# One queue of loads, expert weights scaled on ScalarE, and one 512-element scan per pair: a change to an eight-core transformer-and-scan kernel

## The chip, the cores and the metric

One Trainium2 chip, eight cores. Each core works on one sequence of 512 tokens with 128 channels and exchanges nothing with the others. The metric is the device time in microseconds of the slowest core. TensorE (PE) multiplies, VectorE (DVE), ScalarE (ACT) and GpSimd (POOL) work element by element, SyncE (SP) only issues transfers.

## The reference

Four layers with residual sums, each behind a layer norm without weights, on x of shape (8, 512, 128):

```
x = x + attention(norm(x))   # 16 heads of 8, rotary, causal window of 64, softmax, projection
x = x + experts(norm(x))     # top 2 of 8 experts; silu(x W1) * (x W2), then W3, hidden size 256
x = x + scan(norm(x))        # h = exp(delta*A)*h + delta*x*B ; y = C.h + D*x ; 16 states per channel
x = x + experts(norm(x))
```

All arithmetic is f32 to the outside. The expert weights are used as a high part in f16 plus a remainder ("low") in f16, and so are the activations, three products for each.

## The kernel before, in words

Tokens lie in four tiles of 128 (index n or t). Every engine runs its own instruction stream; all streams are made from one list, SCHEDULE, of steps "name:index". Each engine takes from the list the steps in which it has a part, in list order, and executes them strictly in that order, so the list sets what stands behind what on each engine. Semaphores carry the data dependences.

The steps of the attention for tile n: xn (centre and scale on DVE, transpose on PE, copy on ACT), qkv (three f32 products on PE), rope (three DVE products), va (values copied by ACT), stack (q by DVE, k by POOL, high and low parts), tr (eight transposes on PE, one copy on ACT), m and red (scores and their maxima, PE then DVE), neg, q2, p and e (scores again, exponentials on ACT), v, yc, y, yt, out (sums, division, projection, residual). vz fills constant columns of the values on POOL. The statistics of tile 0 stand ahead of the list; stat:0 does those of tiles 1 to 3 together.

The expert weights come in twelve pieces of 128x512 (two experts' w1, w2 or w3 each). wh:k makes the high part of piece k on ACT (L663). wl:k makes the low part: pieces 0 to 2 on DVE in one instruction (L421); for pieces 3 to 11 POOL first scales the f32 weights in place (L592) and then subtracts (L594).

norm:3n is the bn_aggr on DVE, norm:3n+1 the inverse root on POOL (L603, L605), norm:3n+2 centre and scale on DVE (L438). enter:b turns 256 tokens into a block, route:b finds the experts. Blocks 0 and 1 are the first expert layer, 2 and 3 the second; up:n and down:n are the 32 pairs of block and expert. In up:n PE does twelve products of 256 columns (L924 to L926), ACT silu (L689), DVE the product with the other branch (L467); split:n makes the high part on ACT (L696) and the low one on POOL (L556); down:n is 12 short products on PE (L964 to L966) and two sums into X on DVE (L477).

The scan works in two halves of 256 tokens with eight pairs of channel groups each. decay:k is four selecting products on PE (L997) and two Exp of 256 on ACT (L745); drive:k four products on PE and one DVE product (L515); state:k two DVE scans of 128x256 (L527) and a POOL product (L566); gather:g sums the states of two pairs on PE (L1030); four buffers hold the POOL products, so state:k on POOL waits for an earlier gather. fill:k is two products on zeros that only keep PE busy.

ACT issues four loads (qkvT, small, idents, projT), SP the others in this order: X tile 0, ident, X tiles 1 to 3, masks, w1, w2, the scan's weights, w3. X lies in HBM token by token, so that each transfer has pieces of 512 bytes.

Of the kernel before, what the change touches and what calls it, by code (L numbers as in the profile page):

```python
# [100 lines left out]
v:6 v:7 casts:0 wl:10 yt:2 up:1 y:3 wh:11 out:2 split:0 split:1 up:2 gates:0 yt:3 down:0 up:3 out:3 split:2 down:1  # L101
norm:3 norm:4 up:4 down:2 split:3 norm:5 up:5 down:3 split:4 split:5 up:6 down:4 enter:1 wl:11 up:7 down:5 split:6
split:7 up:8 route:1 up:9 down:6 split:8 gates:1 up:10 down:7 split:9 split:10 norm:6 norm:7 up:11 down:8 split:11
up:12 norm:8 down:9 up:13 split:12 scan_in:0 down:10 delta_1:0 down:11 delta_2:0 up:14 parts:0 down:12 split:13
inputs_B:0 up:15 decay:0 drive:0 drive:1 split:14 down:13 state:0 state:1 decay:1 inputs_C:0 decay:2 split:15 drive:2
# [1090 lines left out]
```

## Time and profile before

| what | us |
|---|---|
| three runs of the kernel before | 168.65, 177.99, 167.07 (median 168.65) |
| the profiled execution, own time | 167.72 |
| its span, slowest core (core 2) | 165.3 |
| spans of the eight cores | 162.4 to 165.3 |
| PE busy over the span of core 2 | 137.2 |
| DVE, POOL, ACT busy | 124.9, 96.9, 88.9 |

The span runs from the first to the last instruction of a core; 2.4 us of the execution's own time lie around it. All rows below are of core 2 unless a row says otherwise. Busy time says how much work an engine has; who sets the end is read from the chain of waits, stage by stage.

### The profile page before, as it was taken

Reading aid. Unit: us, or ns where it says so; the run is one execution under the profiler, and the core shown is the slowest. Engines: PE = TensorE matmul, PEld = TensorE weight load, DVE = VectorE, ACT = ScalarE, POOL = GpSimd, SP = SyncE. Lnnn points to the kernel's source line nnn. Section 1 sums busy time; section 2 is a strip of 40 time slices with the busy share of each in tenths; the row PEclk is TensorE's granted clock in tenths of the full one; section 3 lists DMA queues with packets and bytes.
Section 4 is the critical chain, followed back from the end, with each engine's and each line's share of the span. In section 5 each row is a group of like instructions: output and inputs, shape, how many; then the busy total and the mean of one; then the engine's idle time right before and its main releaser. Section 6 shows DMA issues by size and latency. Waiting matters only on the chain.

```text
span 164.7 us, 4420 instructions; the slowest of 8 cores (162.4 to 165.3 us)
## 1 busy us (share of the span) xinstructions
PE 137.9 (84%) x1672; PEld 101.5 (62%) x1673; DVE 124.8 (76%) x340; ACT 88.9 (54%) x180; POOL 97.0 (59%) x100
## 2 busy tenths in 40 slices
PE   7838997988999699999976975397787999999962
PEld 2424663664568598889865653154354778988951
DVE  3288598977657588598688999959999968786651
ACT  3013159686388356654899546435563544655540
POOL 2277111499999868959213986065436958455580
PEclk9975599999999999999999999879999999999999
DMA  3899300000000000000000000000000000001001
GB/s 111 259 307 335 144 4 2 4 4 0 4 8 0 4 0 0 4 2 4 0 0 0 4 0 0 0 6 2 0 0 0 4 0 0 4 7 31 0 0 32
DMA packets 2916, 5.29 MB, mean 32 GB/s; under 512 B 400, under 2 KB 2384, under 8 KB 2512
## 3 DMA queue, kind: packets, MB, share of 16 engines
q1 hardware_dynamic: 2320, 4.65, 8.8%
...
## 4 chain that ended last, share of the span: by engine, by line
PE 38%; POOL 26%; DVE 16%; ACT 8%; issue 7%; DMA 4%; SPq 0%; DVEq 0%; POOLq 0%; ACTq 0%
POOL w_w L592 8%; PE bank L924 5%; PE bank L926 5%; PE bank L925 5%; POOL m_hl L556 5%; POOL s_hc L566 4%; DVE s_hst L527 4%; DMA X<-x_dram 4%; PE bank L964 3%; DVE a_mx L380 3%; PE bank L966 3%; PE bank L965 3%; PE bank L997 3%; PE bank L1030 2%; POOL w_w3l L594 2%
## 5 line engine op out<-in xcount | busy, mean ns | idle before, releaser
L556 POOL TENSOR_TENSOR m_hl<-m_hf,m_hh 128x512 f16<-128x512 f32 x32 | 36.8, 1161 | 25.5 <-ACT m_hh L696 25.2
L467 DVE TENSOR_TENSOR m_hf<-m_su,bank 128x512 f32<-128x512 f32 x32 | 21.8, 682 | 12.5 <-ACT m_su L689 4.9
L689 ACT ACTIVATE m_su<-bank 128x512 f32<-128x512 f32 x32 | 19.1, 596 | 20.5 <-PE bank L926 20.3
L566 POOL TENSOR_TENSOR s_hc<-s_hst,s_Crep 128x512 f32<-128x512 f32 x16 | 20.2, 1273 | 15.0 <-DVE s_hst L527 14.7
L964 PE MATMUL bank<-w_w3h,m_hh 128*128 128x128 f16 x128 | 23.1, 219 | 3.1 <-DVE X L477 1.6
L997 PE MATMUL bank<-s_parts,k_sel 128*128 128x256 f16 x128 | 17.5, 276 | 8.4 <-DVE s_parts L508 3.5
L966 PE MATMUL bank<-w_w3h,m_hl 128*128 128x128 f16 x128 | 23.1, 219 | 0.0
L965 PE MATMUL bank<-w_w3l,m_hh 128*128 128x128 f16 x128 | 23.1, 219 | 0.0
L696 ACT CAST m_hh<-m_hf 128x512 f16<-128x512 f32 x32 | 19.5, 614 | 6.1 <-DVE m_hf L467 6.1
L477 DVE SCALAR_TENSOR_TENSOR X<-bank,m_gate,X 128x128 f32<-128x128 f32 x64 | 19.4, 344 | 3.3 <-PE bank L966 3.0
L745 ACT ACTIVATE s_abar<-bank,k_small 128x256 f32<-128x256 f32 x32 | 13.4, 471 | 13.1 <-PE bank L997 13.0
L997 PEld LDWEIGHTS bank<-s_parts,k_sel 128*128 128x128 f16 x128 | 11.4, 99 | 14.2 <-issue 5.3
L924 PE MATMUL bank<-m_xh,w_w1h 128*128 128x256 f16 x64 | 17.4, 273 | 1.4 <-ACT m_su L689 1.3
L924 PE MATMUL bank<-m_xh,w_w2h 128*128 128x256 f16 x64 | 17.5, 273 | 0.4 <-DVE m_hf L467 0.4
L926 PE MATMUL bank<-m_xh,w_w2l 128*128 128x256 f16 x64 | 17.4, 273 | 0.0
L925 PE MATMUL bank<-m_xl,w_w2h 128*128 128x256 f16 x64 | 17.4, 273 | 0.0
L926 PE MATMUL bank<-m_xh,w_w1l 128*128 128x256 f16 x64 | 17.4, 272 | 0.0
L925 PE MATMUL bank<-m_xl,w_w1h 128*128 128x256 f16 x64 | 17.4, 272 | 0.0
L964 PEld LDWEIGHTS bank<-w_w3h,m_hh 128*128 128x128 f16 x128 | 12.5, 98 | 5.5 <-POOL m_hl L556 3.7
L592 POOL TENSOR_SCALAR w_w<-w_w 128x512 f32<-128x512 f32 x9 | 13.5, 1495 | 0.8
L965 PEld LDWEIGHTS bank<-w_w3l,m_hh 128*128 128x128 f16 x128 | 12.5, 98 | 0.2
L966 PEld LDWEIGHTS bank<-w_w3h,m_hl 128*128 128x128 f16 x128 | 12.5, 98 | 0.0
...
## 6 DMA issues: line engine op xcount, KB each, us to landing
...
k_sel<-sel_dram SPq DMA_DIRECT2D x1, 512.0 KB, 10.3
...
w_qkvT<-qkvT_dram ACTq DMA_DIRECT2D x1, 192.0 KB, 3.1
X<-x_dram SPq DMA_DIRECT2D x1, 192.0 KB, 5.8
...
w_BC<-BC_dram SPq DMA_DIRECT2D x1, 128.0 KB, 10.7
...
```

The source lines that it names most:

```text
L467: dve.tensor_tensor(hf[:, n % 2, :], su[:, n % 2, :], v, ALU.mult).then_inc(h_ready, 1)
L556: pool.tensor_tensor(hl[:, n % 4].rearrange("p c t -> p (c t)"), hf[:, n % 2, :], hh[:, n % 4].rearrange("p c t -> p (c t)"), ALU.subtract ...
L566: pool.tensor_tensor(hc[:, k % 4], hst[:, p], Crep[:, s, :].unsqueeze(1).broadcast_to([P, 2, HT]), ALU.mult).then_inc(hc_ready, 1)
L592: pool.tensor_scalar(w, w, W_UP[n], None, ALU.mult).then_inc(w_scaled, 1)
L696: act.copy(hh[:, n % 4].rearrange("p c t -> p (c t)"), hf[:, n % 2, :]).then_inc(hh_ready, 1)
L924: pe.matmul(out, wh, xh[:, b, :], start=True, stop=False)
L925: pe.matmul(out, wh, xl[:, b, :], start=False, stop=False)
L926: return pe.matmul(out, wl, xh[:, b, :], start=False, stop=True)
L964: pe.matmul(out, hh[:, slot, c, tok], W["w3h"][:, e, c, :], start=(c == 0), stop=False)
L965: pe.matmul(out, hh[:, slot, c, tok], W["w3l"][:, e, c, :], start=False, stop=False)
L966: ins = pe.matmul(out, hl[:, slot, c, tok], W["w3h"][:, e, c, :], start=False, stop=(c == HC - 1))
L997: ins = pe.matmul(bank[:, j, :], K["sel"][:, g * P:(g + 1) * P], parts[:, s, part, low, :], start=(low == 0), stop=(low == 1))
```

## The change

- ACT issues no load any more. SP issues all, in this order: X tile 0; "first" (qkvT, ident and the small constants as one tensor, 594 f32 a partition, 297 KB); X tile 1; X tiles 2 and 3; "second" (masks, the two 16-bit identities and projT, 512 f32 a partition, 256 KB); w1; w2; the scan's weights; w3. X and the output lie in HBM partition by partition, so that a partition's tokens are one piece.
- The statistics of tile 1 are a step of their own (stat:1), those of tiles 2 and 3 another (stat:2), each with its own load semaphore and its own inverse root on POOL.
- Pieces 3 to 11 of the expert weights are scaled in place by ACT, right behind the high part in wh:k; POOL only subtracts.
- In the first half of the scan, one DVE scan of 512 elements takes both groups of a pair. The first decay of the second group is 0.0, set once on POOL at the start, and ACT's Exp of that group writes 255 elements from the second on.
- The whole list SCHEDULE is another one. Among the moves: rope:0 stands behind xn:1 and its statistics; wh:0 ahead of xn:2; tr:3 ahead of p:2, v:2 and v:3; norm:0 behind red:7; gather:1 and inputs_B:1 ahead of decay:8, gather:2 behind decay:10; fill:1 from the front of the first expert layer to behind scan_out:1.

```diff
-SMALL = sum(width for _, width in SMALLS)
+FIRSTS = (("qkvT", 3 * C), ("ident", P), *SMALLS)
+SECONDS = (("mask_q", P), ("mask_k", P), ("ident_bf", P // 2), ("ident16", P // 2), ("projT", C))
+FIRST, SECOND = (sum(width for _, width in members) for members in (FIRSTS, SECONDS))
-xn:0 qkv:0 va:0 stat:0 rope:0 xn:1 qkv:1 stack:0 tr:0 xn:2 rope:1 m:0 va:1 va:2 qkv:2 vz:0 xn:3 m:1 stack:1 tr:1 red:0
-rope:2 red:1 qkv:3 wh:0 wh:1 neg:0 stack:2 e:0 q2:0 m:2 va:3 red:2 rope:3 red:3 neg:1 tr:2 p:0 m:3 p:1 wl:0 wl:1 q2:1
-red:4 stack:3 m:4 yc:0 e:1 wh:2 v:0 v:1 wh:3 wd:0 p:2 e:2 wh:4 e:3 wl:2 m:5 wh:5 wh:6 y:0 p:3 red:5 yc:1 neg:2 yt:0
...
-v:2 v:3 tr:3 out:0 y:1 m:6 q2:2 wh:7 wl:3 wl:4 wl:5 wh:8 yt:1 red:6 p:4 out:1 wh:9 wl:6 norm:0 e:4 m:7 e:5 v:4 red:7
-neg:3 p:5 e:6 q2:3 norm:1 fill:0 fill:1 norm:2 p:6 yc:2 v:5 wl:7 enter:0 p:7 e:7 y:2 wl:8 wl:9 route:0 wh:10 up:0 yc:3
...
-down:14 drive:3 decay:3 gather:0 state:2 state:3 decay:4 down:15 norm:9 norm:10 drive:4 drive:5 norm:11 decay:5
-decay:6 scan_in:1 state:4 state:5 delta_1:1 drive:6 decay:7 drive:7 delta_2:1 parts:1 state:6 state:7 decay:8
-inputs_B:1 gather:1 gather:2 decay:9 drive:8 drive:9 state:8 state:9 decay:10 inputs_C:1 gather:3 scan_out:0
-scan_sum:0 norm:12 decay:11 drive:10 drive:11 decay:12 decay:13 norm:13 norm:14 state:10 state:11 enter:2 gather:4
...
+xn:0 stat:1 qkv:0 stat:2 xn:1 qkv:1 rope:0 va:0 stack:0 tr:0 wh:0 vz:0 xn:2 va:1 rope:1 m:0 qkv:2 xn:3 m:1 va:2
+stack:1 red:0 rope:2 tr:1 qkv:3 red:1 neg:0 stack:2 q2:0 m:2 wh:1 tr:2 red:2 p:0 rope:3 e:0 red:3 e:1 m:3 wl:0 p:1
+neg:1 stack:3 wl:1 v:0 va:3 wh:2 m:4 q2:1 wh:3 wh:4 yc:0 e:2 v:1 red:4 tr:3 p:2 y:0 m:5 yt:0 red:5 e:3 p:3 neg:2 wl:2
+m:6 wl:3 wh:5 wh:6 wl:4 q2:2 v:2 v:3 wd:0 yc:1 p:4 red:6 out:0 e:4 y:1 wh:7 casts:0 m:7 yt:1 wh:8 e:5 wh:9 wl:5 wl:6
+p:5 wl:7 wl:8 red:7 out:1 neg:3 wh:10 norm:0 norm:1 q2:3 v:4 v:5 yc:2 norm:2 e:6 fill:0 p:6 y:2 enter:0 p:7 v:6
...
+gather:1 state:6 state:7 inputs_C:1 decay:8 decay:9 drive:8 drive:9 state:8 state:9 decay:10 gather:2 scan_sum:0
+gather:3 decay:11 scan_out:0 norm:12 decay:12 drive:10 drive:11 decay:13 norm:13 gather:4 norm:14 state:10 state:11
...
+scan_sum:1 split:21 gather:7 down:18 scan_out:1 fill:1 norm:15 norm:16 down:19 norm:17 up:22 down:20 enter:3 up:23
+down:21 split:22 route:3 up:24 split:23 split:24 down:22 up:25 down:23 gates:3 up:26 split:25 split:26 down:24 up:27
...
+STATS = ((0,), (1,), (2, 3))
-                dve.wait_ge(x_rest, 16)
-                for t in range(1, NT):
+                dve.wait_ge((x_second, x_rest)[k - 1], 16)
+                for t in STATS[k]:
                     dve.bn_stats(ast[:, t, :], X[:, t, :]).then_inc(stats_ready, 1)
-                dve.wait_ge(stats_ready, NT)
-                for t in range(1, NT):
+                dve.wait_ge(stats_ready, STATS[k][-1] + 1)
+                for t in STATS[k]:
                     ins = dve.bn_aggr(amv[:, t, :], ast[:, t, :])
                 ins.then_inc(amv_ready, 1)
 
             def center(n):
 
-                dve.wait_ge(arstd_ready, min(n, 1) + 1)
+                dve.wait_ge(arstd_ready, min(n, 2) + 1)
...
+                if s == 0:
+                    if k == 0:
+                        dve.wait_ge(breaks_made, 1)
+                    dve.tensor_tensor_scan(hst[:, p].rearrange("p j t -> p (j t)"), abar[:, p].rearrange("p j t -> p (j t)"),
+                                           psX[k % 2].rearrange("p j t -> p (j t)"), 0.0, ALU.mult, ALU.add).then_inc(state_ready, 1)
+                    return
                 for j in range(2):
-                    before = 0.0 if s == 0 else hst[:, p, j, HT - 1:HT]
+                    before = hst[:, p, j, HT - 1:HT]
...
-                those = slice(0, 1) if k == 0 else slice(1, NT)
+                those = slice(STATS[k][0], STATS[k][-1] + 1)
...
-                    pool.wait_ge(w_high, k + 1)
-                    pool.tensor_scalar(w, w, W_UP[n], None, ALU.mult).then_inc(w_scaled, 1)
...
+            pool.memset(abar[:, :, 1, 0:1], 0.0).then_inc(breaks_made, 1)
...
+                if k not in LOW_ON_VECTOR:
+                    act.mul(w, w, W_UP[n]).then_inc(w_scaled, 1)
...
-                    ins = act.activation(abar[:, p, j, :], psE[:, j, :], ACT.Exp, scale=W["A"][:, g:g + 1])
+                    first = int(k < PAIRS and j == 1)
+                    ins = act.activation(abar[:, p, j, first:], psE[:, j, first:], ACT.Exp, scale=W["A"][:, g:g + 1])
-            for name in ("qkvT", "small", "idents", "projT"):
-                load(name)
...
-            sp.dma_start(X[:, 0:1, :], xin[:, 0:1, :]).then_inc(x_first, 16)
-            load("ident")
-            sp.dma_start(X[:, 1:NT, :], xin[:, 1:NT, :]).then_inc(x_rest, 16)
-            for group in ("masks", "w1", "w2", "s", "w3"):
+            sp.dma_start(X[:, 0:1, :], x_in[:, 0:1, :]).then_inc(x_first, 16)
+            load("first")
+            sp.dma_start(X[:, 1:2, :], x_in[:, 1:2, :]).then_inc(x_second, 16)
+            sp.dma_start(X[:, 2:NT, :], x_in[:, 2:NT, :]).then_inc(x_rest, 16)
+            for group in ("second", "w1", "w2", "s", "w3"):
...
-            "ident": ("ident",), "qkvT": ("qkvT",), "small": ("small",), "idents": ("idents",), "masks": ("masks",),
-            "projT": ("projT",), "w1": ("w1",), "w2": ("w2",), "w3": ("w3",), "s": ("xd", "BC", "sel", "selT"),
+            "first": ("first",), "second": ("second",), "w1": ("w1",), "w2": ("w2",), "w3": ("w3",), "s": ("xd", "BC", "sel", "selT"),
...
-    maps = [{"x_dram": np.ascontiguousarray(a["L0_attn_a_x"][c]), **shared} for c in range(CORES)]
+    maps = [{"x_dram": np.ascontiguousarray(a["L0_attn_a_x"][c].reshape(NT, P, C).transpose(1, 0, 2)), **shared}
+            for c in range(CORES)]
```

The list's other lines are re-ordered in the same manner. The new low-part step waits for w_scaled, which ACT now raises.

## Rows read from the trace of the kernel before

**Rows 1.** Spans and granted clock of two cores (the cores view).

```profile
core 2: 165.3 us, clock 0.953
core 7: 163.2 us, clock 0.969
```

**Rows 2.** The chain that ended last, core 2, 30 to 57 us: start, us, what.

```profile
31.51 1.52 POOL w_w L592
...
42.70 0.20 POOL m_spread L603
...
54.97 1.12 POOL m_hl L556
```

**Rows 3.** Groups of instructions by line, whole span of core 2: busy, mean ns | idle before.

```profile
L592 POOL TENSOR_SCALAR w_w<-w_w 128x512 f32<-128x512 f32 x9 | 13.4, 1494 | 0.8
L594 POOL TENSOR_TENSOR w_w1l<-w_w,w_w1h 128x512 f16<-128x512 f32 x3 | 3.5, 1155 | 0.2
L663 ACT ACTIVATE w_w1h<-w_w 128x512 f16<-128x512 f32 x4 | 2.5, 632 | 0.0
L362 DVE TENSOR_TENSOR a_rot<-a_rot_cos,a_rot_sin 128x256 f32<-128x256 f32 x4 | 1.7, 416 | 0.0
L515 DVE TENSOR_TENSOR bank<-bank,s_Brep 128x512 f32<-128x512 f32 x16 | 10.3, 686 | 2.1 <-PE bank L997 1.9 <-DVE m_xl L445 0.2
```

**Rows 4.** Stages of core 2: busy us (x count) of PE, PEld, DVE, ACT, POOL; PEclk, DMA share, GB/s.

```profile
8.00:20.00 12.00, 7.66 (x42) 5.31 (x43) 8.95 (x24) 2.10 (x5) 6.36 (x8) 0.58 0.88 296
20.00:57.00 37.00, 32.72 (x660) 21.26 (x659) 28.20 (x76) 24.86 (x50) 26.69 (x24) 1.00 0.01 3
```

**Rows 5.** DMA issues of core 2: KB each, us from issue to landing.

```profile
X<-x_dram SPq DMA_DIRECT2D x1, 192.0 KB, 6.5
```

**Rows 6.** DVE of core 2 in order of time: start, us, op, idle before.

```profile
8.16 0.68 DVE L330 BATCH_NORM_STATS2 a_st<-X 128x6 f32<-128x128 f32 x3 [2.51 <-DMA X<-x_dram]
...
10.52 0.76 DVE L341 TENSOR_SCALAR a_xn<-X,a_mv,a_rstd 128x128 f32<-128x128 f32 x1 [0.63 <-POOL a_rstd L575]
...
12.30 2.72 DVE L341 TENSOR_SCALAR a_xn<-X,a_mv,a_rstd 128x128 f32<-128x128 f32 x1
...
41.31 0.25 DVE L432 BATCH_NORM_AGGREGATE m_mv<-m_st 128x2 f32<-128x6 f32 x2
...
110.31 1.30 DVE L515 TENSOR_TENSOR bank<-bank,s_Brep 128x512 f32<-128x512 f32 x2 [1.86 <-PE bank L997]
```

**Rows 7.** PE of core 2 in order of time.

```profile
11.33 0.48 PE L787 MATMUL psT<-k_ident,a_xn 128*128 128x128 f32 x1 [3.41 <-DVE a_xn L341]
...
35.52 0.23 PE L816 MATMUL bank<-k_idents,a_qs 128*128 128x128 f16 x1
...
48.19 0.27 PE L924 MATMUL bank<-m_xh,w_w1h 128*128 128x256 f16 x1
...
56.13 0.23 PE L964 MATMUL bank<-w_w3h,m_hh 128*128 128x128 f16 x1 [1.39 <-POOL m_hl L556]
...
105.80 1.01 PE L997 MATMUL bank<-s_parts,k_sel 128*128 128x256 f16 x4 [3.46 <-DVE s_parts L508]
```

**Rows 8.** DVE of core 7 in order of time.

```profile
6.08 0.68 DVE L330 BATCH_NORM_STATS2 a_st<-X 128x6 f32<-128x128 f32 x3 [0.60 <-DMA X<-x_dram]
...
8.75 0.33 DVE L341 TENSOR_SCALAR a_xn<-X,a_mv,a_rstd 128x128 f32<-128x128 f32 x1
```

**Rows 9.** PE of core 7: its first expert product.

```profile
44.98 0.27 PE L924 MATMUL bank<-m_xh,w_w1h 128*128 128x256 f16 x1
```

**Rows 10.** Loads of w1, w2, w3 on SP, core 2: issue ns, first and last start; landing.

```profile
L1059 SPq DMA_DIRECT2D w_w<-w_dram x3: 432/432/609, 2.6 to 7.1; - x3
...
DMA to landing us min/median/max: 10.1/12.1/13.4
```

**Rows 11.** ACT of core 2: the copy of tile 2's transpose.

```profile
16.04 0.27 ACT L636 COPY a_xnT<-psT 128x128 f32<-128x128 f32 x1
```

**Rows 12.** POOL of core 2: the constant columns of the values.

```profile
12.35 2.60 POOL L617 MEMSET a_v<- 128x2944 f32 x1
```

More of the change, by code:

```diff
@@ L101 @@
[L101 to L105, printed above, removed]
@@ new lines @@
+wl:10 wl:11 up:4 down:2 split:3 split:4 out:3 norm:3 up:5 down:3 norm:4 norm:5 up:6 split:5 down:4 enter:1 up:7
+split:6 split:7 down:5 up:8 route:1 down:6 up:9 down:7 norm:6 split:8 split:9 up:10 gates:1 up:11 norm:7 split:10
+down:8 norm:8 up:12 down:9 split:11 split:12 scan_in:0 up:13 down:10 delta_1:0 down:11 delta_2:0 up:14 parts:0
+split:13 inputs_B:0 down:12 up:15 decay:0 split:14 drive:0 drive:1 down:13 decay:1 inputs_C:0 state:0 state:1 decay:2
+drive:2 split:15 down:14 drive:3 state:2 state:3 decay:3 gather:0 down:15 norm:9 decay:4 drive:4 norm:10 drive:5
@@ new lines @@
+decay:5 norm:11 state:4 state:5 scan_in:1 delta_1:1 drive:6 decay:6 drive:7 delta_2:1 decay:7 inputs_B:1 parts:1
+gather:1 state:6 state:7 inputs_C:1 decay:8 decay:9 drive:8 drive:9 state:8 state:9 decay:10 gather:2 scan_sum:0
+gather:3 decay:11 scan_out:0 norm:12 decay:12 drive:10 drive:11 decay:13 norm:13 gather:4 norm:14 state:10 state:11
+enter:2 decay:14 drive:12 drive:13 state:12 state:13 decay:15 up:16 route:2 gather:5 up:17 split:16 split:17 drive:14
+drive:15 up:18 gates:2 split:18 state:14 up:19 split:19 down:16 state:15 gather:6 up:20 down:17 up:21 split:20
@@ L350, in rope @@
                 if n == 0:
-                    dve.wait_ge(*loaded["small"])
+                    dve.wait_ge(*loaded["first"])
                 dve.wait_ge(qkv_up, n + 1)
@@ L886, in turned_back @@
                 for r in range(HG):
[L887 removed]
+                    last = pe.transpose(psO[:, r * P:(r + 1) * P], yc[:, r * P:(r + 1) * P], K["ident"])
                 last.then_inc(yo_up, 1)
@@ L1158, in upper, with pairs @@
         return (np.ascontiguousarray(x.astype(f)).view(np.uint32) >> 16).astype(np.uint16)
+    def pairs(x):
+        return np.ascontiguousarray(x.reshape(P, -1)).view(f)
     return {
-        "ident": np.eye(P, dtype=f), "idents": np.stack([upper(np.eye(P)), np.eye(P, dtype=np.float16).view(np.uint16)], 1),
-        "masks": upper(np.stack([np.where(m, 0, NEG) for m in (mask_q, mask_k)], 1)),
+        "ident": np.eye(P, dtype=f), "ident_bf": pairs(upper(np.eye(P))), "ident16": pairs(np.eye(P, dtype=np.float16)),
+        "mask_q": pairs(upper(np.where(mask_q, 0, NEG))), "mask_k": pairs(upper(np.where(mask_k, 0, NEG))),
         "cos": np.cos(ang).astype(f), "sin": np.sin(ang).astype(f), "nsin": (-np.sin(ang)).astype(f),
@@ L1185 @@
     lay.update(constants())
-    lay["small"] = np.concatenate([lay.pop(n).reshape(P, width) for n, width in SMALLS], 1).astype(np.float32)
+    for whole, members in (("first", FIRSTS), ("second", SECONDS)):
+        lay[whole] = np.concatenate([lay.pop(n).reshape(P, width) for n, width in members], 1, dtype=np.float32)
     shared = {n + "_dram": np.ascontiguousarray(v) for n, v in lay.items()}
-    maps = [{"x_dram": np.ascontiguousarray(a["L0_attn_a_x"][c]), **shared} for c in range(CORES)]
+    maps = [{"x_dram": np.ascontiguousarray(a["L0_attn_a_x"][c].reshape(NT, P, C).transpose(1, 0, 2)), **shared}
+            for c in range(CORES)]
     arrays = maps[0]
@@ L1191 @@
     dram = {n[:-5]: nc.dram_tensor(n, v.shape, mybir.dt.from_np(v.dtype), kind="ExternalInput").ap() for n, v in arrays.items()}
-    out = nc.dram_tensor("out_dram", (T, C), F32, kind="ExternalOutput").ap()
+    out = nc.dram_tensor("out_dram", (P, NT, C), F32, kind="ExternalOutput").ap()
     build(nc, dram["x"], out, dram)
     r = run_bass_kernel_spmd(nc, maps, core_ids=list(range(CORES)))
-    return np.stack([r.results[c]["out_dram"] for c in range(CORES)])
+    return np.stack([r.results[c]["out_dram"].transpose(1, 0, 2).reshape(T, C) for c in range(CORES)])
```

69 lines of the change are left out of this document (29 added, 40 removed).

## The prediction

> **What bounds the kernel now.** First the spans of the cores: they differ by 2 us, and the metric takes the slowest, so I compare core 2 with core 7 [rows 1]. Then the chain of waits, the groups by line for durations, the stages, and each engine in order of time where an edit touches it.
>
> In the chain the reader should see one unbroken run on GpSimd. From 31.51 us it alternates scalings of 1.5 us and subtractions of 1.16 us, eight pairs up to 54.97, broken only by the root of the first layer norm at 42.70; then comes the remainder of expert 0 [rows 2], for which PE idled 1.39 us before down:0 at 56.13 [rows 7]. The nine scalings are 13.4 us of GpSimd [rows 3], but that is not the prize: PE has 32.7 us of work in the 37 from 20 to 57 [rows 4]. The 4.3 left are a ceiling on what this stretch can give while the same PE work stands in it, at full clock already.
>
> At the start core 2 sits until X's last tiles are there: 192 KB took 6.5 us from the issue [rows 5], and DVE, after 2.51 us of waiting, took the statistics at 8.16. Only behind them came rope:0 and xn:1, at 10.52 [rows 6]. PE transposed tile 1 at 11.33 after 3.41 us of idling [rows 7], so the product that rope:0 needs had been ready since about 7.9. The granted clock over 8 to 20 us is 0.58 of 2.4 GHz, so mostly the lower level of 1.2 [rows 4]. Core 7 is a natural experiment: its X was there early, the statistics came at 6.08, xn:1 at 8.75 [rows 8] and its first expert product at 44.98 [rows 9] against 48.19 [rows 7]. So 2.1 us at X are 3.2 us at the expert layer, and 2.1 of span [rows 1].
>
> **Part by part, against the profiled execution's own time of 167.7** (165.3 of span and 2.4 around it; 0.9 under the median of 168.65).
>
> *Loads.* Ahead of X's last tiles stand 64 + 297 + 64 KB on one queue; before, 64 + 64 KB stood there and 361 KB of ScalarE's were under way beside them. I expect "first" at about 5 us and X's last part at 6 to 7. PE's first transpose, which needs "first", stands behind products on zeros up to about 6, so up to there a later landing is free; each us beyond costs one. Then rope:0 starts at 8 and xn:1 at about 7.5. Core 7's rope:0 too had to wait for PE until 8, so a core like it gains less than 1; the metric gains what the late cores lose. Bounds: 0 if X lands at 8 again; 4.5 if X is early and PE also keeps the upper clock (7.66 us of PE work between 8 and 20 at a mean of 0.58 would take 3 us less [rows 4], of which DVE, 8.95 busy there, lets part through). I take -2.6, between core 7's 2.1 and 3.2. "Second" has to be there for tr:0 at about 10.7. Its 256 KB at the 296 GB/s of 8 to 20 us [rows 4] are 0.9 us behind X, so it costs nothing even if X comes at 8.
>
> *wh:0 ahead of xn:2.* A new wait: ScalarE stands at wh:0 until w1 is in, and behind it are the copy for xn:2 and the values of tile 1, and so PE's qkv:2 and m. The first of the weight loads was issued at 2.6 and took 10.1, so w1 was in at 12.7 [rows 10]; about the same bytes stand ahead of it now. tr:0's copy ends near 12.5, so the wait is some 0.2, and the copy for xn:2 comes at about 13.4 instead of 16.04 [rows 11]. This lies inside the 2.6.
>
> *vz beside xn:2.* The memset of 2.60 us on GpSimd [rows 12] and xn:2 on DVE, 2.72 us for what takes 0.33 in core 7's xn:1 [rows 6, 8], end together. Both still stand right behind stack:0, so this 2.4 us stays. The Trainium skill, page "SBUF — State Buffer", section "Who interferes with whom", says that VectorE in its two-port modes and GpSimd lock each other out of a shared port pair for a whole instruction, while ScalarE never waits there; the trace agrees, with the 2.72. By it the nine scalings that leave GpSimd free DVE as well, an estimate of up to 1 us more than my sum.
>
> *Scaling on ScalarE.* GpSimd drops nine instructions of 1.5 us, ScalarE gains nine. The nearest row is the high part's 0.63 [rows 3], of which some 0.1 overlaps the next: nine are about 4.9 us. ScalarE is busy 24.9 of the 37 us [rows 4], so it has room (67% becomes 80%, over 85 if the stretch shrinks), but a wh is now a block of 1.1 us ahead of an exponential: cost 1.0 (bounds 0 and 2.4, four blocks in the way in part). On the gain side two delays end. The root at 42.70 [rows 2] started 1.15 us after its statistics, ready at 41.55 [rows 6], because it stood behind a subtraction. And PE's 1.39 before down:0 ends [rows 7]. Together -2.5 (bounds -0.6, if PE's own order or DVE is next at once, and -3.4 with 0.9 for piece 11's scaling inside the expert layer). Next late is the chain of attention steps between PE, DVE and ScalarE.
>
> *The list.* tr:3 ran at 35.52 behind v:2 and v:3 [rows 7], though its stack was done before GpSimd's scaling at 31.51 [rows 2]. Ahead of them it brings m:6 and what follows sooner. With the 2.5 this has to stay under the 4.3. I take -1.0 (0 to -1.8). norm:0 now stands behind red:7, which works against it.
>
> *Second half of the scan.* PE waited 3.46 us at decay:8 for the parts, with gather:1 and inputs_B:1 queued behind [rows 7]; afterwards DVE waited 1.86 for drive:8 [rows 6]. Now those two run inside the 3.46. DVE is busy nearly throughout on either side, so its 1.86 is what can be had: -1.6 (0 to -1.9).
>
> *One scan of 512.* Joining saves the fixed part. Two products of 256 against one of 512, 2x416 against 686 ns, put that at 0.15 a pair [rows 3], or 1.2 us for eight; fixed parts overlap in a row of instructions, so I take a third: -0.4 (0 to -1.2). The Exp of 255 elements and the small memset are nothing. fill:1 moves equal PE work from one busy stretch to another: 0.
>
> Sum: -2.6 -2.5 +1.0 -1.0 -1.6 -0.4 = -7.1, so 160.6 us, 4.8% under the median.
>
> **Rivals.** *PE takes it back.* For: PE is busy 88% of 20 to 57. Then only core 7's 2.1 and the 1.39 at down:0 stay, less 0.4 for ScalarE: 167.7 - 3.1 = 164.6. *The clock holds.* With PE's gap at the start closed, the upper clock stays: loads -4.5, GpSimd -3.2, list -1.8, scan -2.3, ScalarE +0.6: 156.5. Against: core 7, whose gap was short, still lost 0.031 of 163.2 us, which is 10 us at the lower level against 15.5 on core 2 [rows 1]. *X lands no earlier,* since all eight cores load at once: loads 0, the rest -4.5: 163.2. *ScalarE is held by w1.* If the loads interleave so that w1 lands with the last of them, 7.1 + 13.4 = 20.5 [rows 10], the copy for xn:2 comes at 21.1 instead of 16.04, and those 5.1 become 6.2 at the expert layer, going by core 7's extra 1.1. With the rest's -4.5 that is 169.4, slower than before; it decides from w1 at about 19.7. Against: w1 at 12.7.
>
> The Trainium skill, "DMA: Bandwidth & Descriptors", section "Queues, rings and completion order", says that each DMA engine takes turns between the queues that have work. By it X's last 192 KB also waited on ScalarE's loads, and 681 KB up to its end become 553; the trace bears this out so far as those 192 KB took 6.5 us. Scaled by bytes, the landing moves from 8.1 to about 7, and the loads would be worth 1.2 to 2, an estimate, so some 161.6 in all.
>
> **How the numbers follow.** The forecast of 160.6 (158 to 163) has 0.48; PE takes it back 0.22; the clock holds 0.12; X no earlier 0.10; ScalarE held by w1 0.04; several small losses at once, 165 to 168, 0.04. The range 156.0 to 165.5 leaves out the last two and parts of the second and third. No change that a measurement can tell is within 2% of 168.65, so 165.3 to 172.0. Nearly all of the first four cases, 0.92, lies below; I leave 0.05 of it to the inside: faster 0.87, same 0.10, slower 0.03.
>
> **What the profile after would show.** X's last statistics by 7 us and xn:1 by 8; the first score products at 13 to 14 us; the copy for xn:2 near 13.4, with no long wait for w1; the low subtractions on GpSimd with idle time between them; the first expert product near 42 and down:0 within 7 us of it; ScalarE busy over 75% in between; no wait over 1 us of DVE at drive:8; scans of about 1.2 us in the first half. I am wrong if ScalarE heads the chain in the attention, if PE's clock stays low past 20 us, or if the expert layer starts early and the end does not come early.

## The result, and the profile after

The changed kernel takes 162.34 us in the median of six runs (161.31 to 174.41), the kernel before 168.32 (167.07 to 177.99) in as many: a ratio of 0.966 [0.961, 0.971], so 6.0 us less. The forecast was 160.6 with a range of 156.0 to 165.5. The time lies inside it, 1.7 above the forecast. Ratios and intervals are of fast executions alone: one like the 174.41, in which four cores had a clock of 0.80 to 0.87, is left out, and so is the profiled one, 1.6% above the fastest. The stages show where the 1.7 comes from: one of them went the other way.

The profiled execution took 163.84 us; its mean clock of 0.974 lies among those of four others (0.972 to 0.981). Spans and granted clock of three cores (the cores view):

```profile
core 2: 159.5 us, clock 0.979
core 5: 161.0 us, clock 0.968
core 7: 158.2 us, clock 0.962
```

Core 2 went from 165.3 to 159.5, core 7 from 163.2 to 158.2 [rows 1]. To find where, I take events that both kernels have from the timeline of the engines: the first row maximum of the attention (red:0 on DVE), the silu of up:0, up:8 and up:15, the first scan of the second half, and the end.

| stretch of core 2, us | before | after | difference |
|---|---|---|---|
| start to first maximum | 17.86 | 15.12 | -2.74 |
| attention, to the silu of up:0 | 32.50 | 33.63 | +1.13 |
| up:0 to up:8 | 17.93 | 16.36 | -1.57 |
| up:8 to up:15 | 18.05 | 17.78 | -0.27 |
| up:15 to the first scan of the second half | 25.17 | 22.93 | -2.24 |
| from there to the end | 53.79 | 53.68 | -0.11 |
| span | 165.3 | 159.5 | -5.8 |

The last -0.11 is peculiar to core 2. It is one of two cores (with core 5) that lose 1.0 us there to a collision of DVE with GpSimd, shown under h1; the other six go from 53.2 to 54.2 us before to 52.6 to 52.8 after.

**The chain of waits** shows what the change did to the bound. The shares of the chain by engine from the page, after (core 5) and then before (core 2):

```profile
PE 46%; DVE 30%; issue 8%; ACT 6%; POOL 3%; DMA 3%; SPq 1%; DVEq 0%; POOLq 0%; ACTq 0%
```

```profile
PE 37%; POOL 26%; DVE 16%; ACT 8%; issue 6%; DMA 4%; SPq 0%; DVEq 0%; POOLq 0%; ACTq 0%
```

The run of eight pairs on GpSimd [rows 2] is gone; its 23 points went to PE and DVE. Whether the freed 13.4 us of GpSimd are a gain hangs on how much shorter that other chain is.

**The start.** DVE and ACT of core 2 in order of time (start, us, operation, idle before); they answer to [rows 6] and [rows 11]:

```profile
6.94 0.49 DVE L336 BATCH_NORM_STATS2 a_st<-X 128x6 f32<-128x128 f32 x2 [1.62 <-DMA X<-x_dram]
7.62 0.32 DVE L347 TENSOR_SCALAR a_xn<-X,a_mv,a_rstd 128x128 f32<-128x128 f32 x1
10.42 2.71 DVE L347 TENSOR_SCALAR a_xn<-X,a_mv,a_rstd 128x128 f32<-128x128 f32 x1
```

```profile
12.12 0.63 ACT L665 ACTIVATE w_w1h<-w_w 128x512 f16<-128x512 f32 x1
13.55 0.27 ACT L638 COPY a_xnT<-psT 128x128 f32<-128x128 f32 x1 [0.80 <-PE psT L792]
```

The last statistics stand at 6.94 instead of 8.16, xn:1 at 7.62 instead of 10.52, and wh:0 at 12.12 did not wait for w1. The copy of xn:2 is at 13.55 (forecast 13.4). It is no earlier because xn:2 still takes 2.71 us: GpSimd's memset stands beside it, 10.46 to 13.06.

```profile
10.46 2.60 POOL L624 MEMSET a_v<- 128x2944 f32 x1
...
38.66 1.15 POOL L600 TENSOR_TENSOR w_w3l<-w_w,w_w3h 128x512 f16<-128x512 f32 x1
```

**The attention** is the stretch that grew. Stages of core 2 and of core 7 (busy us and count of PE, PEld, DVE, ACT, POOL; PEclk, DMA share, GB/s); the first two rows answer to [rows 4]:

```profile
8.00:20.00 12.00, 8.79 (x79) 6.04 (x79) 10.57 (x24) 4.90 (x10) 7.05 (x10) 0.86 0.87 292
20.00:57.00 37.00, 33.68 (x655) 22.49 (x654) 26.89 (x77) 28.34 (x57) 15.18 (x17) 0.95 0.01 3
38.00:46.00 8.00, 6.08 (x104) 3.51 (x106) 4.12 (x13) 5.25 (x12) 3.73 (x5) 0.79 0.01 3
```

```profile
8.00:20.00 12.00, 9.45 (x69) 6.52 (x69) 9.59 (x21) 3.64 (x9) 6.73 (x8) 0.57 0.87 285
38.00:46.00 8.00, 5.99 (x137) 3.74 (x141) 5.49 (x17) 6.39 (x14) 4.38 (x5) 1.00 0.01 3
```

Before, every core had 0.96 or more in each window from 20 to 57 us. Now cores 0 to 5 have 0.79 from 38 to 46 us, a second stretch partly at the lower level (1.2 GHz), and the rows of PE and DVE of core 2 show what goes ahead of it:

```profile
38.99 0.88 DVE L390 TENSOR_SCALAR a_qs<-a_mx 128x16 f16<-128x16 f32 x1
```

```profile
39.92 0.40 PE L849 MATMUL psT<-k_second,a_qs 128*128 128x128 f16 x4 [1.50 <-DVE a_qs L390]
...
42.52 1.06 PE L825 MATMUL bank<-k_second 128*128 128x512 bf16 x2
...
47.30 0.27 PE L922 MATMUL bank<-m_xh,w_w1h 128*128 128x256 f16 x1
...
53.05 0.22 PE L962 MATMUL bank<-w_w3h,m_hh 128*128 128x128 f16 x1
```

PE idles 1.50 us for neg:3, a DVE step on 16 columns which stands behind out:1 and takes 0.88 beside a subtraction of GpSimd; the same line took 0.20 at 31.41, with GpSimd idle. After it two score products take 1.06 us (0.59 for two of them at 29.09). Cores 6 and 7 have the same gap (1.51 us) and keep the upper level behind it, but they have 0.57 from 8 to 20. Cores 3 and 4 tell the price of the second stretch by itself: 1.00 from 8 to 20 us, 0.79 from 38 to 46, and an attention of 33.3 and 33.4 us, where it is 31.8 at the full clock (f3 and h1, below): 1.5 us. up:0 is at 47.30, 0.9 earlier than before and not near 42; down:0 is 5.75 behind up:0 instead of 7.94 [rows 7], so the 1.39 is gone. On core 7 up:0 came at 46.98, 2.0 us later than before [rows 9].

**The scan.** The same two engines in the second half, core 2, and the groups by line of core 5 (busy, mean ns | idle before):

```profile
102.18 2.33 DVE L533 TENSOR_TENSOR_SCAN s_hst<-s_abar,bank 128x512 f32<-128x512 f32 x2
...
105.82 2.65 DVE L538 TENSOR_TENSOR_SCAN s_hst<-s_abar,s_hst,bank 128x256 f32<-128x256 f32 x4
```

```profile
101.95 0.60 PE L995 MATMUL bank<-s_parts,k_sel 128*128 128x256 f16 x4 [0.40 <-DVE s_parts L513]
```

```profile
L533 DVE TENSOR_TENSOR_SCAN s_hst<-s_abar,bank 128x512 f32<-128x512 f32 x8 | 9.3, 1202 | 0.0
L667 ACT ACTIVATE w_w<-w_w 128x512 f32<-128x512 f32 x9 | 5.7, 630 | 0.0
```

The wait of PE for the parts fell from 3.46 to 0.40, and DVE has none left at drive:8, where it had 1.86. The eight scans of 512 are 9.3 us of DVE; before, the first half's sixteen of 256 were 9.6 (the groups by line of core 2 before).

```profile
L527 DVE TENSOR_TENSOR_SCAN s_hst<-s_abar,bank 128x256 f32<-128x256 f32 x16 | 9.6, 664 | 0.0
```

The clock changed there as well. Stages of the kernel before, core 2 and then core 7:

```profile
102.00:112.00 10.00, 6.48 (x51) 3.51 (x49) 7.95 (x16) 5.03 (x13) 3.60 (x3) 0.83 0.01 2
105.50:109.00 3.50, 3.20 (x22) 1.59 (x22) 2.91 (x6) 1.38 (x4) 0.12 (x1) 0.51 0.00 0
```

```profile
102.00:112.00 10.00, 8.62 (x56) 4.94 (x57) 6.93 (x13) 3.95 (x11) 3.45 (x3) 0.66 0.01 3
```

Before, every core has such a low stretch between 101 and 110 us. On core 2 it begins at the end of PE's 3.46 us of idling, and what PE then does ahead of drive:8 runs at the lower level: the four products of decay:8 take 1.01 us [rows 7], the same four 0.60 above. The changed kernel has 1.00 from 57 us to the end of the second expert layer on all eight cores. So the 2.24 us of this stretch are not shown to be the order of steps alone.

### The profile page after: what moved, and what is told of

It is laid out like the page before. It is cut to its first block, busy times and chain, and to the rows that moved or that the text cites. A ratio compares the mean times of both kernels' runs of the same rounds, so it can differ in the third digit from the quotient of the medians.

```text
span 161.0 us, 4411 instructions; the slowest of 8 cores (157.7 to 161.0 us)
## 1 busy us (share of the span) xinstructions
PE 136.3 (85%) x1673; PEld 101.0 (63%) x1673; DVE 124.7 (77%) x332; ACT 93.8 (58%) x189; POOL 84.2 (52%) x94
## 4 chain that ended last, share of the span: by engine, by line
PE 46%; DVE 30%; issue 8%; ACT 6%; POOL 3%; DMA 3%; SPq 1%; DVEq 0%; POOLq 0%; ACTq 0%
PE bank L922 7%; PE bank L923 6%; PE bank L924 6%; PE bank L825 4%; DVE bank L520 4%; DVE s_hst L538 4%; DVE s_hst L533 3%; PE bank L962 3%; DVE a_mx L385 3%; PE bank L964 3%; PE bank L963 3%; DMA X<-x_dram 3%; DVE m_hf L472 3%; PE bank L881 2%; DVE X L482 2%
## 5 line engine op out<-in xcount | busy, mean ns | idle before, releaser
L693 ACT ACTIVATE m_su<-bank 128x512 f32<-128x512 f32 x32 | 19.1, 596 | 13.4 <-PE bank L924 13.2
L750 ACT ACTIVATE s_abar<-bank,k_first 128x256 f32<-128x256 f32 (+1 forms) x32 | 13.4, 471 | 9.6 <-PE bank L995 9.5
L825 PE MATMUL bank<-k_second 128*128 128x512 bf16 x32 | 10.7, 419 | 2.3 <-DVE a_mx L385 1.5
```

## The experiments

The stretches below are medians over the eight cores of each profile; only ratios come with an interval.

| kernel | first max. | attention | up:0-8 | up:15 to scan 2 | scan 2 to end |
|---|---|---|---|---|---|
| before | 16.45 | 32.6 | 17.9 | 25.3 | 53.7 |
| after | 15.1 | 33.5 | 16.4 | 22.9 | 52.7 |
| e1 scaling alone | 16.7 | 34.5 | 17.2 | 27.0 | 53.7 |
| e2 loads alone | 15.3 | 32.2 | 17.9 | 26.2 | 53.0 |
| e3 scan of 512 alone | 16.65 | 32.8 | 17.9 | 25.3 | 53.0 |
| e4 list alone | 16.1 | 35.8 | 23.2 | 23.2 | 53.2 |
| f1 list and scaling | 16.3 | 33.3 | 16.4 | 23.5 | 52.7 |
| f2 after, GpSimd scales | 15.25 | 36.8 | 22.9 | 22.9 | 52.7 |
| f3 after, vz later | 13.5 | 32.9 | 16.4 | 23.7 | 53.2 |
| f4 after, old front | 15.1 | 32.4 | 17.9 | 22.9 | 52.6 |
| g1 after, no scaling | 15.1 | 31.7 | 16.4 | 23.7 | 53.2 |
| g2 f3, neg:3 first | 13.9 | 33.0 | 16.4 | 22.9 | 52.7 |
| g3 f3, low parts on DVE | 13.5 | 32.5 | 16.5 | 23.2 | 52.6 |
| h1 f3 with filled gaps | 13.4 | 31.8 | 16.4 | 23.3 | 52.8 |

**e1: the scaling on ScalarE alone, in the kernel before.**

```diff
-                    pool.wait_ge(w_high, k + 1)
-                    pool.tensor_scalar(w, w, W_UP[n], None, ALU.mult).then_inc(w_scaled, 1)
...
+                if k not in LOW_ON_VECTOR:
+                    act.mul(w, w, W_UP[n]).then_inc(w_scaled, 1)
```

> The kernel before with one edit: ScalarE scales pieces 3 to 11, GpSimd only subtracts; old list, loads and scans. By the sum of the prediction (-2.5 +1.0) about 1.5 us under before. Rival, read from the changed kernel (the stretch from the first maximum to the first silu got 1.1 to 3.6 us longer there): ScalarE's nine instructions stand ahead of exponentials and cost as much as GpSimd gives back, so 0 to +2 us, with the first silu later than before on the same core and the step from silu 0 to silu 8 1.5 us shorter.

Measured: 170.62 us, 1.015 [1.006, 1.024]: longer by 0.6 to 2.4%, with GpSimd freed. The eight pairs from up:0 are 0.8 us shorter, the attention 1.9 and the stretch up to the second half 1.7 longer. The chain of core 3 (start, us, what) shows the price:

```profile
34.27 1.09 ACT a_prob L652 x2
35.36 0.52 ACT w_w3h L661
35.88 0.52 ACT w_w L663
36.40 0.52 ACT w_w1h L661
36.91 0.52 ACT w_w L663
37.43 0.17 ACT a_yT L656
...
37.73 0.35 PE psT L900
```

In the old list wh:5 and wh:6 stand ahead of the copy that PE's projection of out:0 needs. Doubling each wh makes 1.0 us of it 2.1. So the scaling needs a list in which the pieces are spread.

**e2: the loads alone** (new layouts, order and split statistics; old list, GpSimd scales, two scans).

```diff
-xn:0 qkv:0 va:0 stat:0 rope:0 xn:1 qkv:1 stack:0 tr:0 xn:2 rope:1 m:0 va:1 va:2 qkv:2 vz:0 xn:3 m:1 stack:1 tr:1 red:0
+xn:0 qkv:0 va:0 stat:1 stat:2 rope:0 xn:1 qkv:1 stack:0 tr:0 xn:2 rope:1 m:0 va:1 va:2 qkv:2 vz:0 xn:3 m:1 stack:1 tr:1 red:0
-            for group in ("masks", "w1", "w2", "s", "w3"):
+            for group in ("second", "w1", "w2", "s", "w3"):
```

> The kernel before with the new loads, layouts and the split statistics, both statistics steps where stat:0 stood; old list otherwise, scaling and scans. By the prediction -2.6 us. Rival, from core 7 of both traces (first maximum at 15.36 and 15.14): only cores whose X came late gain, and since rope:0 and xn:1 still stand behind the statistics in this list the first maximum comes at 15.4 to 16 on all cores, worth 1.5 to 2.5 us on the slowest, and the spans of the cores lie closer together. Below 1 us of gain would say that the new order of the start, not the loads, did it.

Measured: 165.95 us, 0.985 [0.977, 0.993], so 2.6 us less (1.2 to 3.9), the size of the term; the first maximum came 1.15 us earlier in the median of the cores. Where the rest of the 2.6 arises the profile does not show.

**e3: the scan of 512 alone.**

```diff
+                    dve.tensor_tensor_scan(hst[:, p].rearrange("p j t -> p (j t)"), abar[:, p].rearrange("p j t -> p (j t)"),
+                                           psX[k % 2].rearrange("p j t -> p (j t)"), 0.0, ALU.mult, ALU.add).then_inc(state_ready, 1)
```

> The kernel before with the scan of 512 elements in the first half (one instruction a pair, Exp of 255, the small memset). By the prediction -0.4 us (0 to -1.2). Rival: the scan's half of the kernel shortened by 2.3 to 4 us in the changed kernel because of this edit; then this one alone gives over 1.5 us.

Measured: 167.63 us, 0.5 under the 168.13 of the kernel before beside it; by the ratio, 0.993 [0.989, 0.998], 1.1 us less (0.4 to 1.9). The trace shows less: four scans of 256 in a row took 2.41 us on DVE, two of 512 take 2.32 to 2.33, four times over, so 0.3 us, and the stretch that holds them stays at 25.3. The wait of PE for the parts stayed at 3.41 us (core 5), so this edit does not touch what the list does there.

**e4: the list alone** (with the split statistics that it needs; old loads, GpSimd scales, two scans).

```diff
-red:4 stack:3 m:4 yc:0 e:1 wh:2 v:0 v:1 wh:3 wd:0 p:2 e:2 wh:4 e:3 wl:2 m:5 wh:5 wh:6 y:0 p:3 red:5 yc:1 neg:2 yt:0
+neg:1 stack:3 wl:1 v:0 va:3 wh:2 m:4 q2:1 wh:3 wh:4 yc:0 e:2 v:1 red:4 tr:3 p:2 y:0 m:5 yt:0 red:5 e:3 p:3 neg:2 wl:2
```

> The kernel before with the new list and the statistics in two steps; old loads (both statistics steps wait for the same transfer), GpSimd scaling, scans of 256. By the prediction about -2.6 us (-1.0 in the attention, -1.6 in the scan). Rival: the new list makes the attention longer (the stretch from the first maximum to the first silu over 33 us instead of 32) and gives 3 us in the scan, so 0 to -2 us; with GpSimd still scaling, ahead of more waits, even a loss is possible.

Measured: 174.77 us, 1.033 [1.023, 1.044]. The front of the expert layer takes 23.2 us for eight pairs instead of 17.9.

**f1: list and scaling together** (e4 with the edit of e1).

> The kernel before with two edits: the new list and the scaling on ScalarE; old loads and scans. Alone, scaling gave +1.5% and the list +3.3%. If the parts add, this is 5% slower than before, near 176 us. If the list is laid out round ScalarE's pieces (the rival, and now my theory), the two cancel most of each other's cost: the whole change without its loads (-1.5%) and long scan (-0.7%) would be 165 to 166.5 us.

Measured: 164.16 us, 0.979 [0.971, 0.987]. Apart they cost 1.5 and 3.3%, together they gain 2.1% (1.3 to 2.9).

**f2: the changed kernel with the scaling back on GpSimd** (the edit of e1 reversed).

> The changed kernel with the scaling back on GpSimd (new loads, list and long scan). If the parts add, ScalarE's scaling costs and undoing it gives 160 us. If the new list needs it, GpSimd's scalings stand ahead of the k stacks, the root and the remainders and the time is 169 to 172 us, with the step from silu 0 to silu 8 over 20 us instead of 16.4.

Measured: 173.81 us (172.32 to 175.67) beside 167.78 (167.34 to 168.99) of the kernel before, 3.6% above it; the runs gave no interval for the ratio. The chain of core 2:

```profile
57.99 1.16 POOL m_hl L567
...
59.23 1.50 POOL w_w L600
...
60.81 1.16 POOL w_w2l L602
...
62.05 1.50 POOL w_w L600
...
63.63 1.15 POOL w_w3l L602
64.78 1.12 POOL m_hl L567
```

The new list leaves wl:9 to wl:11 inside the expert layer, behind up:0 and down:1. With 2.65 us a piece they hold the remainder of an activation back by 5.5 us; with 1.16 a piece they hide. PE's clock from 20 to 57 us is 0.91 there as well, against 0.95. The list was drawn for a free GpSimd, and costs more than it brings without it.

**f4: the old front with the new tail** (new loads and the scan of 512; GpSimd scales; old list up to scan_in:0, the new one from there).

```diff
-down:8 norm:8 up:12 down:9 split:11 split:12 scan_in:0 up:13 down:10 delta_1:0 down:11 delta_2:0 up:14 parts:0
...
+split:6 split:7 up:8 route:1 up:9 down:6 split:8 gates:1 up:10 down:7 split:9 split:10 norm:6 norm:7 up:11 down:8
+split:11 up:12 norm:8 down:9 up:13 split:12 scan_in:0 down:10 delta_1:0 down:11 delta_2:0 up:14 parts:0 split:13
```

> New loads, long scan, GpSimd scaling, and a list that is the old one up to the scan and the new one from scan_in:0 on. If the gain of the scan part (silu 15 to the first scan of the second half, 25.2 to 26.5 us before, 22.9 after) comes from the new order of gather and decay there, it appears here too, 2 to 3 us beside the loads' and the long scan's 3.6: 161.5 to 163 us, as fast as the whole change without touching the weights. If it comes from something ahead of the scan, this stays at about 164.5.

Measured: 163.28 us, 0.973 [0.968, 0.977]. Nearly the whole gain, without moving the weights: 22.9 us from up:15 to the second half come with the tail of the list alone, and the old front of the expert layer keeps its 17.9. The attention takes 32.4 us, less than the 33.5 of the change.

**f3: vz behind stack:1**, in the changed kernel.

```diff
-xn:0 stat:1 qkv:0 stat:2 xn:1 qkv:1 rope:0 va:0 stack:0 tr:0 wh:0 vz:0 xn:2 va:1 rope:1 m:0 qkv:2 xn:3 m:1 va:2
-stack:1 red:0 rope:2 tr:1 qkv:3 red:1 neg:0 stack:2 q2:0 m:2 wh:1 tr:2 red:2 p:0 rope:3 e:0 red:3 e:1 m:3 wl:0 p:1
+xn:0 stat:1 qkv:0 stat:2 xn:1 qkv:1 rope:0 va:0 stack:0 tr:0 wh:0 xn:2 va:1 rope:1 m:0 qkv:2 xn:3 m:1 va:2
+stack:1 vz:0 red:0 rope:2 tr:1 qkv:3 red:1 neg:0 stack:2 q2:0 m:2 wh:1 tr:2 red:2 p:0 rope:3 e:0 red:3 e:1 m:3 wl:0 p:1
```

> The changed kernel with one step moved: vz (the 2.6 us memset on GpSimd) behind stack:1 instead of ahead of xn:2. In the changed kernel DVE's xn:2 takes 2.7 us beside it on every core and PE idles 2 us. If that collision is on the path, xn:2 takes 0.4 us, the first maximum comes 1.5 to 2.4 us sooner and the whole is 1 to 2 us faster. Rival: DVE and PE take it back within the attention as they took back core 2's early X, so 0 to -0.5 us.

Measured: 161.13 us, 0.959 [0.953, 0.965], beside 0.966 [0.961, 0.971] for the change: 0.7% less, with intervals that overlap. DVE of core 2, and the stages of cores 1 and 7:

```profile
10.39 0.34 DVE L347 TENSOR_SCALAR a_xn<-X,a_mv,a_rstd 128x128 f32<-128x128 f32 x1
13.28 1.28 DVE L385 TENSOR_REDUCE a_mx<-bank 128x4 f32<-128x512 f32 x2
```

```profile
8.00:20.00 12.00, 9.33 (x123) 6.04 (x122) 11.28 (x30) 6.10 (x12) 7.16 (x9) 1.00 0.93 303
```

```profile
8.00:20.00 12.00, 9.51 (x78) 6.42 (x79) 9.13 (x26) 4.62 (x10) 7.07 (x10) 0.72 0.90 296
```

The step takes 0.34 instead of 2.71 once the memset stands elsewhere. Core 1 kept the upper clock throughout and ended at 154.6 us; core 7, with 0.72 in its start, at 159.2. One kernel, one execution: 4.6 us between two cores. The clock's share is at most 3.6, as 1.0 of it lies behind the start of the second half, where both have 1.00 (the collision under h1). The attention is 31.8 us on cores 1, 2 and 3, which have 0.97 or more from 13 to 57 us, and 32.8 to 33.3 on the others, which lose clock either from 13 to 20 (0, 4, 7) or from 38 to 46 (5, 6).

**g1: nobody scales pieces 3 to 11**, in the changed kernel. Their remainders are then made from unscaled weights, so this kernel leaves out a part of the work; it serves to price the nine instructions.

```diff
-                if k not in LOW_ON_VECTOR:
-                    act.mul(w, w, W_UP[n]).then_inc(w_scaled, 1)
...
-                    pool.wait_ge(w_scaled, low_rank(k))
+                    pool.wait_ge(w_high, k + 1)
```

> The changed kernel without any scaling of the expert weights of pieces 3 to 11 (their remainders are then made from unscaled weights; that part of the result is left wrong). Everything else, list and loads, is as changed. It prices ScalarE's nine instructions in place. The prediction charged them 1.0 us: then this is 161.3. Rival: they are what made the attention 1.1 to 3.6 us longer, since e and the copies stand behind them: then 159 to 160, with the stretch from first maximum to first silu back at 31 to 32 us instead of 33.3 to 35.4. If the time is 162, the new list or the clock is what costs there.

Measured: 162.97 us, 0.968 [0.961, 0.975], against 0.966 with them. Nine instructions of ScalarE, 5.7 us of work, cost nothing that the time of the slowest core can tell. The trace shows a price of 0.5 us: the two cores with a clock of 1.00 (0 and 2) have an attention of 31.3, where f3 and h1 have 31.8 at that clock. GpSimd's subtraction comes earlier there beside neg:3, which takes 0.36 us instead of 0.88, and PE idles 0.99 us for it instead of 1.50:

```profile
38.28 0.36 DVE L390 TENSOR_SCALAR a_qs<-a_mx 128x16 f16<-128x16 f32 x1
```

In this profile no core has a low stretch from 38 to 46 us, and the attention takes 31.7 in the median; but five cores have 0.91 from 85 to 105 us, where the changed kernel had 1.00 on all, and the stretch up to the second half takes 23.7 us instead of 22.9.

**g2: neg:3 and q2:3 ahead of out:1**, and with them p:6 ahead of v:4 and e:6 ahead of norm:2, in f3, so that PE waits less there (the lines are parts of the list).

```diff
-red:7 out:1 neg:3 wh:10 norm:0 norm:1 q2:3 v:4 v:5 yc:2 norm:2 e:6 fill:0 p:6 y:2
+red:7 neg:3 q2:3 out:1 wh:10 norm:0 norm:1 p:6 v:4 v:5 e:6 yc:2 norm:2 fill:0 y:2
```

> The kernel with vz moved, and the end of the attention re-ordered: neg:3 and q2:3 ahead of out:1, p:6 ahead of v:4 and v:5, e:6 ahead of norm:2. In the changed kernel DVE took neg:3 0.9 us after the last maximum and 0.88 us long beside a GpSimd subtraction, and PE waited 1.5 us for it, after which its clock fell. If that chain sets the first silu, this gives 0.7 to 2 us over the kernel with vz moved (161.1). If PE's own work is what bounds there, 0 to 0.3.

Measured: 161.83 us, 0.964 [0.959, 0.968], beside 0.959 [0.953, 0.965] for f3: nothing gained. PE's wait of 1.51 us became two of 0.62 and 0.61 (core 2). Cores 0 and 2, at a clock of 1.00, have an attention of 31.8 as in f3, so at that clock the wait was not what bounded it; cores 6 and 7 still have a low stretch there.

**g3: the remainders of pieces 9 to 11 on DVE**, in f3.

```diff
-LOW_ON_VECTOR = (0, 1, 2)
+LOW_ON_VECTOR = (0, 1, 2, 9, 10, 11)
```

> The kernel with vz moved, and the low parts of pieces 9 to 11 made on DVE in one instruction of 0.69 us (scale and subtract) like those of 0 to 2, so ScalarE has three scalings of 0.54 us fewer and GpSimd three subtractions of 1.16 us fewer, at the seam of attention and expert layer. If ScalarE's queue is the limit there, -0.5 to -1.5 us. If DVE is, 0 to +1.

Measured: 162.50 us, 0.967 [0.962, 0.971]: nothing gained either, and likelier a little lost.

**h1: PE's gaps filled with products on zeros**, in f3; fill:1 is taken out of the tail.

```diff
-xn:0 stat:1 qkv:0 stat:2 xn:1 qkv:1 rope:0 va:0 stack:0 tr:0 wh:0 xn:2 va:1 rope:1 m:0 qkv:2 xn:3 m:1 va:2
...
-p:5 wl:7 wl:8 red:7 out:1 neg:3 wh:10 norm:0 norm:1 q2:3 v:4 v:5 yc:2 norm:2 e:6 fill:0 p:6 y:2 enter:0 p:7 v:6
...
-scan_sum:1 split:21 gather:7 down:18 scan_out:1 fill:1 norm:15 norm:16 down:19 norm:17 up:22 down:20 enter:3 up:23
+xn:0 stat:1 qkv:0 stat:2 xn:1 fill:2 qkv:1 rope:0 va:0 stack:0 tr:0 wh:0 xn:2 va:1 rope:1 fill:3 m:0 qkv:2 xn:3 m:1
...
+wl:5 wl:6 p:5 wl:7 wl:8 red:7 out:1 neg:3 wh:10 norm:0 norm:1 fill:1 fill:4 q2:3 v:4 v:5 yc:2 norm:2 e:6 fill:0 p:6
...
+split:20 scan_sum:1 split:21 gather:7 down:18 scan_out:1 norm:15 norm:16 down:19 norm:17 up:22 down:20 enter:3 up:23
```

> The kernel with vz moved, plus short products on zeros (two of 512 columns, 0.43 us a step) in three places where PE idled: one ahead of qkv:1, one ahead of m:0, two ahead of q2:3; the one in the tail is taken out. Theory: what the changed kernel loses in the attention is PE's clock, low in a second stretch round 38 to 46 us on six of eight cores, after PE's 1.5 us wait for neg:3. With the gaps filled the granted clock stays 1.00 from 26 to 50 us on all cores and the time is 159.5 to 160.5. Rival: the clock falls all the same or the fills delay the real products, 161 to 162.5.

Measured: 159.86 us, 0.949 [0.944, 0.954], the best of all; against the changed kernel's 0.966 [0.961, 0.971] that is 1.8% less, and the intervals lie apart. Against f3, on which it is built, it is 1.0%, and the two intervals still touch (0.953 and 0.954), so that the time alone does not prove the fills' own share; the clock and the attention of all eight cores do. PE of core 2 and its stages:

```profile
36.62 0.81 PE L770 MATMUL bank<-a_idle 128*128 128x512 bf16 x3
38.00 0.40 PE L849 MATMUL psT<-k_second,a_qs 128*128 128x128 f16 x4 [0.57 <-DVE a_qs L390]
```

```profile
8.00:20.00 12.00, 10.10 (x126) 6.30 (x125) 11.07 (x28) 5.49 (x11) 7.28 (x9) 1.00 0.95 298
38.00:46.00 8.00, 7.37 (x192) 5.43 (x193) 3.72 (x18) 6.30 (x12) 2.07 (x3) 1.00 0.01 3
```

The clock is 1.00 from 8 to 57 us on every core, and the attention 31.8 us on all eight (31.9 on core 1). The spread that is left (154.6 to 157.4) has three parts. The first maximum lies between 13.1 and 14.2 us. In the scan four cores (0, 1, 5, 6) have a low stretch and take 23.7 to 24.5 us from up:15 to the second half, where the four without one take 22.9; core 1 and core 3:

```profile
95.00:105.00 10.00, 8.00 (x60) 4.39 (x62) 9.00 (x16) 6.29 (x17) 4.01 (x4) 0.88 0.01 2
```

```profile
95.00:105.00 10.00, 7.41 (x62) 3.82 (x62) 9.76 (x18) 7.15 (x19) 4.48 (x4) 1.00 0.01 2
```

The third part has nothing to do with the clock. Behind the scan, cores 2, 5 and 6 take 1.0 us more than the others at 1.00, and one DVE instruction of route:2 makes it. DVE and GpSimd of core 2, then DVE and GpSimd of core 4:

```profile
116.72 1.19 DVE L83 TENSOR_TENSOR m_pick<-k_first,m_idx 128x32 f32<-128x32 f32 x1
116.71 1.16 POOL L567 TENSOR_TENSOR m_hl<-m_hf,m_hh 128x512 f16<-128x512 f32 x1 [0.33 <-ACT m_hh L700]
```

```profile
116.21 0.19 DVE L83 TENSOR_TENSOR m_pick<-k_first,m_idx 128x32 f32<-128x32 f32 x1
116.21 1.22 POOL L567 TENSOR_TENSOR m_hl<-m_hf,m_hh 128x512 f16<-128x512 f32 x1 [0.33 <-ACT m_hh L700]
```

The two start within 0.01 us of each other on both cores. On core 2 DVE's step ends with GpSimd's and takes 1.19 us, on core 4 it takes 0.19. In every profile here with the new tail, the cores with the 1.19 are those whose last stretch is 1.0 us longer: two of eight in the changed kernel, four in f3, four in g1, three in h1. The kernel before has 0.19 on all eight.

## Why the prediction was right, and where it was wrong

The time fell in the range because the terms outside the attention came out close to their size. The attention's terms failed. That the sum missed by no more than 1.7 us is in part luck, as the scan's gain has a share of the clock that I had not foreseen.

- **Loads, -2.6: right.** Core 2 had its first maximum 2.74 us earlier, core 7 0.22, so the late cores gained and the early one did not; e2 measured 2.6 us. My comparison of core 2 with core 7 was misread, though. Of core 7's lead of 3.2 us at the expert layer only 2.1 were left in the span because its clock was low for longer in the scan (0.66 from 102 to 112 us, core 2 0.83), which cost it 1.3 us from up:15 to the second half (26.45 against 25.17). By the same row most of the 10 us that I held against "the clock holds" lay in the scan, and not behind core 7's gap at the start. "X no earlier" fell with the statistics at 6.94, and "ScalarE is held by w1" with wh:0 at 12.12.
- **vz beside xn:2, no gain: right**, and f3 shows that it had been there to take: 0.34 instead of 2.71 us. The Trainium skill, page "SBUF — State Buffer", section "Who interferes with whom", says that VectorE's two-port instructions and GpSimd's shut each other out for a whole instruction; the trace agrees, by these two durations and by the 0.88 and 0.20 of neg. My estimate by that page, up to 1 us more for a DVE without scalings beside it, did not show.
- **GpSimd freed, -2.5: half of it.** The part at down:0 came (1.39 forecast, up:0 to up:8 shorter by 1.57; by e1 the scaling alone gives 0.8 of it in the old list). The part at the root, 1.15, is the step that failed: the root did come off GpSimd's queue, but nothing ended earlier. At a clock of 1.00 the attention of the new list takes 31.8 us (h1, and cores 1 to 3 of f3), and that of the old list took 31.8 too, on core 7 before (47.15 - 15.36). The chain from 30 us to the first expert product on core 2 is PE and DVE but for one pair of exponentials (1.09 us).
- **The list in the attention, -1.0: wrong**, by the same 31.8 on both sides. That tr:3 earlier brings nothing because PE and DVE hand the same steps to and fro in either order fits the chain, but no run moved tr:3 by itself.
- **ScalarE, +1.0: wrong in size, for this list.** g1 puts it at 0.5 in the attention at the full clock, and at nothing that can be told in the time; and it is paid at neg:3 beside GpSimd's subtraction, not as a block ahead of an exponential. e1 shows the same edit in the old list costing 2.5 us in all. It is the place of the pieces that decides, not their sum of 5.7 us.
- **PE's clock past 20 us** was named as what would show me wrong, and it is what turned a zero into +1.1: 0.79 from 38 to 46 us on core 2, behind 1.50 us of idling. I had treated the clock as a matter of the start alone, since before it was 1.00 from 20 to 57, and had not looked at the scan, where it was low on every core. In spans I forecast -7.1 and got -5.8. The attention and the expert front, forecast at -2.5, gave -0.7 (+1.13 - 1.57 - 0.27), 1.8 short; loads and scan, forecast at -4.6, gave -5.1.
- **The scan, -1.6 and -0.4: right in size, in part by luck**, -2.24 up to the second half and -0.11 behind it. f4 gets the same 22.9 us with the old front, and e4 23.2 with scans of 256, so it is the list's tail. But DVE's 1.86 at drive:8, which I took for the price of the order of steps, stood behind PE work at the lower level. By h1, where such a stretch of low clock costs 0.7 to 1.6 us, an estimate of that share is 0.7 to 1.6 of the 2.24; no run separates the two. The scan of 512 gave 0.3 us in the trace, close to my 0.4, with e3's time at -1.1 (-0.4 to -1.9).

Of the rivals, "PE takes it back" was the mechanism of the attention, and I gave it 0.22 because I tied it to no gain in the scan as well. With the gains at the loads and the scan left in, it gives 167.7 - 2.6 - 1.4 - 2.0 = 161.7. "The clock holds" is what h1 made true for 8 to 57 us, by filling the gaps: 159.86, though not its 156.5, since the list had gained nothing in the attention.

What stays open: why the clock stays up behind the same gap on some cores and not on others; how much of f3's 0.7% over the change is the 2.4 us at xn:2 and how much the clock, as in f3 both act at once; and the low stretch in the scan, 0.91 from 85 to 105 us on five cores each of f3 and g1 and on none of the changed kernel, which no run filled and for which I have no cause; where it falls in the kernel before, PE had idled 3.46 us.
